# Split ranks, a shorter opening, the causal mask on TensorE and a new order of evictions in a two-block transformer kernel

## The edit

1. Opening: the q and k groups of block 1 move into periods 0 to 3; only tiles 0 to 3 are normalised ahead of the first group, tiles 4 to 7 between groups. The loads of x and of the output weights wait for weights.
2. Ranks: a rank is split into a multiple of 128 and a remainder. The one-hot matrix is 128 wide instead of 512, four tiles to an instruction, and one matmul with 20 columns replaces four with 5.
3. The softmax mask is added by two matmuls of the identity with the mask, not by VectorE.
4. The transposes ("o", "h") come first among the groups of their step, and ScalarE copies their results before the step's exponentials.
5. The W2 groups among the softmax steps ("u") are evicted by VectorE. Selected groups start two steps earlier.
6. The load of the second output weights (fwo) is cut in four, which wait for weighted sums, where it waited for the end of the first block; four gathers wait too.

```diff
-    r = [("qk", blk, 4 * j + i) for i in range(4)] if n >= 4 else []
+    r = [("qk", blk, 4 * j + i) for i in range(4)]
...
+    r = [("o", 0, qt) for qt in range(4) if OP0[qt] - 1 == u]
+    r += [("o", 1, qt) for qt in range(2) if OP1[qt] - 1 == u]
+    if u == 62:
+        r += [("o", 1, 2)]
+    r += [("h", 0, qt) for qt in range(4) if OP0[qt] + 6 == u]
+    r += [("h", 1, qt) for qt in range(2) if OP1[qt] + 6 == u]
+    if 7 <= u < 11:
+        r += [("t", 29 + u, 0), ("t", 29 + u, 1)]
+    r += [SEL_QK[i] for i in range(16) if 11 + i * 20 // 16 == u]
...
-START_QK = [("qk", 0, g) for g in range(4)]
-for _i in range(12):
-    START_QK += [("qk", 1, _i), ("qk", 0, 4 + _i)]
-START_QK += [("qk", 1, g) for g in range(12, 16)]
-START_GROUPS = START_QK + [("v", t, hf) for t in range(4) for hf in range(2)]
+START_QK = [("qk", 0, g) for g in range(16)]
+START_GROUPS = START_QK + [("v", t, hf) for hf in range(2) for t in range(4)]
...
+STEP_U = [_k for _u in range(NU) for _k in step_groups(_u) if _k[0] == "u"]
+
 EV = {}
 _ca = _cv = 0
 for _k in ORDER:
-    if _k[0] in ("op", "t"):
+    if _k[0] in ("op", "t") or _k in STEP_U:
...
+                if 4 <= m < 9:
+                    e.wait_ge(s_wqk[3 * m - 10], 16)
+                elif 9 <= m < 11:
+                    e.wait_ge(s_wv[1], 16)
                 if 8 <= m < 11:
-                    e.wait_ge(s_g, GI[("qk", 1, 8)] + 1)
+                    e.wait_ge(s_xln, 3)
...
-                if g < 6:
-                    e.wait_ge(s_x0[(1, 3, 4, 5, 6, 7)[g]], 16)
+                if g < 3:
+                    e.wait_ge(s_x0[g + 1], 16)
...
+            e.wait_ge(s_x0[7], 16)
+            e.wait_ge(s_xl[2], 16)
             e.dma_start(out=wo.c(0, 8192), in_=awo[:, :]).then_inc(s_wo, 16)
...
-            e.wait_ge(s_op, 64)
-            e.dma_start(out=wo.c(0, 8192), in_=fwo[:, :]).then_inc(s_fwo, 16)
-            default_row(31)
             split_gain(31)
             for m in range(36, 40):
                 gather_ln(m)
             for i in range(4):
+                e.wait_ge(s_pv, 2 * i + 1)
+                e.dma_start(out=wo.c(2048 * i, 2048), in_=fwo[:, 2048 * i:2048 * i + 2048]
...
+                e.wait_ge(s_pv, 7 + i)
                 gather(r1, i, i, s_yr[i])
...
-            def one_hot(b, c, buf):
-                k = 16 * b + c
-                if c == 0:
-                    e.wait_ge(s_rank, 15 * (b + 1))
-                if c >= 4:
-                    e.wait_ge(s_pkmm, k - 3)
-                e.tensor_scalar(buf, iota.c(0, 512), rank.c(k, 1), None, ALU.is_equal
+            def split_ranks(b):
+
+                e.wait_ge(s_rank, 15 * (b + 1))
+                asc.up(e.tensor_tensor(rgt.ap(0, (4, 16), (1, 4)),
+                                       rank.ap(16 * b, (1, 16), (0, 4)),
+                                       iota.ap(128, (0, 16), (1, 4)), ALU.is_gt))
+                e.wait_ge(s_as, asc.v)
+                asc.up(e.tensor_reduce(rhi.c(0, 16), rgt.ap(0, (4, 16), (1, 4)),
+                                       mybir.AxisListType.X, ALU.add))
+                e.wait_ge(s_as, asc.v)
+                asc.up(e.scalar_tensor_tensor(rlo.c(0, 16), rhi.c(0, 16), -128.0,
+                                              rank.c(16 * b, 16), ALU.mult, ALU.add))
+                asc.up(e.tensor_tensor(req.ap(0, (4, 16), (1, 4)),
+                                       rhi.ap(0, (1, 16), (0, 4)),
+                                       iota.ap(0, (0, 16), (1, 4)), ALU.is_equal))
+                e.wait_ge(s_as, asc.v)
+
+            def values(b):
+
+                e.wait_ge(s_gsp, 64 * (b + 1))
+                e.tensor_tensor(rval.ap(0, (20, 16), (5, 4), (1, 5)),
+                                idc.ap(80 * b, (5, 16), (0, 4), (1, 5)),
+                                req.ap(0, (4, 16), (1, 4), (0, 5)), ALU.mult
+                                ).then_inc(s_rv, 1)
+
+            def one_hot(q, buf, a):
+
+                e.tensor_tensor(buf.ap(a, (128, 4), (1, 128)),
+                                iota.ap(0, (0, 4), (1, 128)),
+                                rlo.ap(4 * q, (1, 4), (0, 128)), ALU.is_equal
                                 ).then_inc(s_oh, 1)
 
-            def add_picks(first, src, c0, v):
-                e.wait_ge(s_pkmm, v)
-                if first:
-                    pkc.up(e.tensor_copy(pk.c(0, 20), src[:, c0:c0 + 20]))
...
+            def take_picks(b, src, c0):
+                e.wait_ge(s_pkmm, 16 * (b + 1))
+                pkc.up(e.tensor_copy(pk.c(0, 20), src[:, c0:c0 + 20]))
...
-            for m in range(1, 8):
+            for m in range(1, 4):
                 x_stats(m)
                 x_shift(m - 1)
                 if m >= 2:
                     keep_turned(m - 2)
-            x_shift(7)
-            phi(START_QK[0])
-            keep_turned(6)
-            phi(START_QK[1])
+            x_shift(3)
+            keep_turned(2)
+            keep_turned(3)
+            for i, key in enumerate(START_QK):
+                phi(key)
+                if i in (5, 8, 11, 14):
+                    x_stats(4 + (i - 5) // 3)
+                if i in (6, 9, 12, 15):
+                    x_shift(4 + (i - 6) // 3)
+                if i in (9, 12, 15):
+                    keep_turned(4 + (i - 9) // 3)
...
+                if n == 18:
+                    split_ranks(0)
+                    values(0)
+                    for q in range(3):
+                        one_hot(q, gm, 512 + 512 * q)
+                if n == 19:
+                    e.wait_ge(s_rkp, 18)
+                    one_hot(3, oh4, 0)
...
                 both = score_pair[u % 2][:, 0:1024].rearrange("p (a b) -> p a b", b=512)
-                e.tensor_tensor(both[:, :, w - 128:w], both[:, :, w - 128:w],
-                                mask.ap(0, (0, 2), (1, 128)), ALU.add
-                                ).then_inc(s_mx, 1)
-                e.wait_ge(s_mx, u + 1)
                 e.tensor_reduce(nm.c(k, 2), both[:, :, 0:w], mybir.AxisListType.X,
                                 ALU.max, negate=True).then_inc(s_nm, 1)
...
+            def keep_up(key):
+                b, c = key[1], key[2]
+                e.wait_ge(s_g, GI[key] + 1)
+                e.tensor_copy(act[b].c(c * 512, 512, n=CF[c]),
+                              pj[BANK[GI[key]]][0:CF[c], 0:512]).then_inc(s_evv, 1)
...
-            for c in range(16):
-                one_hot(1, c, gm.c(512 * (c % 4), 512))
-            add_picks(True, pj[2], 48, 32)
+            split_ranks(1)
+            one_hot(0, gm, 0)
+            values(1)
+            for q in range(1, 4):
+                one_hot(q, gm, 512 * q)
+            take_picks(1, pj[2], 48)
...
+                turns = [k_ for k_ in step_groups(u) if k_[0] in ("o", "h")]
+                for key in turns:
+                    evict(key)
                 if u >= 2:
                     exps(u)
...
-            def pick(b, c, buf, dst, c0):
-                k = 16 * b + c
-                e.wait_ge(s_oh, k + 1)
+            def pick(b, c, dst, c0):
+                e.wait_ge(s_oh, 4 * b + c // 4 + 1)
                 if c == 0:
-                    e.wait_ge(s_gsp, 64 * (b + 1))
-                for rc in range(4):
-                    ins = e.matmul(dst[:, c0 + 5 * rc:c0 + 5 * rc + 5],
-                                   buf.c(buf_at(b, c) + rc * 128, 128),
-                                   idc.c(5 * k, 5), start=False, stop=True,
-                                   skip_group_check=True)
-                ins.then_inc(s_pkmm, 1)
-
-            def buf_at(b, c):
+                    e.wait_ge(s_rv, b + 1)
                 if b == 0:
-                    return 512 + 512 * (c % 4) if c % 4 < 3 else 0
-                return 512 * (c % 4)
+                    buf, a = (gm, 512 + 128 * c) if c < 12 else (oh4, 128 * (c - 12))
+                else:
+                    buf, a = gm, 128 * c
+                e.matmul(dst[:, c0:c0 + 20], buf.c(a, 128), rval.c(20 * c, 20),
+                         start=False, stop=True, skip_group_check=True
+                         ).then_inc(s_pkmm, 1)
...
-                    turn_x(4)
-                    turn_x(5)
-                if i in (1, 2):
-                    turn_x(5 + i)
+                if i in (9, 12, 15, 18):
+                    turn_x(4 + (i - 9) // 3)
...
                 for i in range(2):
-                    ins = e.matmul(
+                    e.matmul(
                         score_bank[u % 2][i][:, 0:128 * (qt + 1)],
                         qk.c(qk_at(b, True, qt, pair), 128, p0=64 * i, n=64),
                         qk.ap(qk_at(b, False, 0, pair), (1024, qt + 1), (1, 128),
-                              p0=64 * i, n=64), start=True, stop=True)
+                              p0=64 * i, n=64), start=True, stop=False,
+                        skip_group_check=True)
+                for i in range(2):
+                    ins = e.matmul(
```

(98 more changed lines are left out.)

62 lines of the change are left out of this document (22 added, 40 removed).

## The computation

```python
# block A: causal linear attention on every token
qkv = layernorm(x) @ w_qkv.T;  q, k = elu(q) + 1, elu(k) + 1
S += k (x) v;  z += k;  o = (q S) / max(q z, 1e-6)      # token by token
x1 = x + layernorm(o @ w_out.T)
# block B: mixture of depths on y = layernorm(x1)
idx = top_k(y @ w_router, 512)        # of 2048 tokens
h = rmsnorm(y[idx]);  att = softmax(causal(q k.T / 8)) v
x_attn = att @ W_out.T;  h2 = rmsnorm(y[idx] + x_attn)
x_ff = (silu(h2 @ W1.T) * (h2 @ W2.T)) @ W3.T           # 2730 wide
y[idx] += x_attn + x_ff;  out = x1 + layernorm(y)
```

## Baseline

| what | value |
|---|---|
| time, median of 3 runs | 1121.57 us (1121.25 to 1229.38) |
| the profiled execution's own time | 1119.91 us, span 1118.4 us |
| busy in the span | PE 961.8 us, DVE 708.1 us, ACT 572.0 us, POOL 248.8 us |
| PE busy at 0 to 25 us | 4.94 us, DMA share 0.88 |
| PE busy at 25 to 50 and 50 to 75 us | 22.80 and 24.84 us, DMA share 1.05 and 0.98 |
| PE busy at 75 to 115 us | 35.87 us, DMA share 0.36 |
| PE busy at 115 to 200 us | 71.31 us, granted clock 0.88 |
| PE busy at 200 to 400 us | 194.84 us, granted clock 1.00 |
| PE busy at 600 to 700 us | 70.03 us, granted clock 0.85 |
| PE busy at 700 to 800 us | 79.72 us (41.01 and 38.71), granted clock 0.95 and 0.97 |
| PE busy at 800 to 900 us | 73.52 us (35.99 and 37.53), granted clock 0.83 and 0.86 |
| one-hot compares (L884) at 600 to 720 us | 16 on DVE, 7.3 us |
| mask additions (L1004) at 670 to 905 us | 62 on DVE, 26.6 us, 429 ns each |

### One profiled run, no edit

One profiled execution on the slowest core, in us unless ns is written; L12 is line 12 of the kernel. 1 busy time (PEld: TensorE's weight loads), 2 busy tenths in 40 slices (PEclk: granted clock), 3 DMA queues, 4 the chain that ended last, 5 costly groups with the idle time before them and its releaser, 6 DMA issues.

```text
span 1118.4 us, 22434 instructions; the slowest of 8 cores (1112.0 to 1118.4 us)
## 1 busy us (share of the span) xinstructions
PE 961.8 (86%) x6612; PEld 481.9 (43%) x6724; DVE 708.1 (63%) x1592; ACT 572.0 (51%) x1199; POOL 248.8 (22%) x597
## 2 busy tenths in 40 slices
PE   2998689999999999999989882788487799999993
PEld 1444345545545455454444441444233344444441
DVE  5434668888889899988877766565555210332443
ACT  4664447667666676675645434565555343332211
POOL 2000113323323233233444231100100030140101
PEclk9999789999999999999999995899799799999997
DMA  8992345445356454343557546566873269661011
GB/s 209 167 208 57 98 124 140 109 128 143 105 124 149 108 124 123 93 107 105 138 118 148 138 78 150 118 102 117 161 100 59 47 94 163 96 138 64 38 57 57
DMA packets 135206, 128.62 MB, mean 115 GB/s; under 512 B 106118, under 2 KB 106630, under 8 KB 134320
## 3 DMA queue, kind: packets, MB, share of 16 engines
q1 hardware_dynamic: 116688, 76.60, 28.0%
q0 software_dynamic: 17824, 50.33, 23.9%
q10 hardware_dynamic: 576, 0.24, 0.1%
HBM read 114.56 MB, written 20.97 MB: 121 GB/s over the span
## 4 chain that ended last, share of the span: by engine, by line
PE 67%; DVE 12%; issue 9%; ACT 7%; DMA 3%; DVEq 1%; POOL 0%; ACTq 0%; POOLq 0%; SPq 0%
PE pj L1474 18%; PE pj L1532 13%; PE pj L1482 9%; PE pOO L1562 8%; PE pj L1516 3%; PE pj L1805 3%; PE pXY L1549 2%; PE pOO L1805 2%; PE pXY L1805 2%; DMA arena<-arena 1%; DVE arena L1008 1%; ACT arena L1356 1%; PE pOO L1621 1%; DVE arena L710 1%; DVE arena L764 1%
## 5 line engine op out<-in xcount | busy, mean ns | idle before, releaser
L1474 PE MATMUL pj<-arena 128*128 128x512 bf16 x1236 | 288.0, 381 | 10.9 <-issue 3.2
L1474 PEld LDWEIGHTS pj<-arena 128*128 128x128 bf16 x1280 | 119.5, 98 | 145.0 <-issue 11.3
L1532 PE MATMUL pj<-arena 128*128 128x512 bf16 (+1 forms) x686 | 159.4, 388 | 12.6 <-ACT arena L1236 7.1
L1482 PE MATMUL pj<-arena 128*128 128x512 bf16 x630 | 152.8, 389 | 1.8 <-issue 0.9
L1562 PE MATMUL pOO<-arena 128*128 128x512 bf16 x484 | 116.1, 380 | 6.6 <-issue 3.2
L764 DVE TENSOR_TENSOR arena<-pXY,arena 128x512 bf16<-128x512 f32 x128 | 82.1, 684 | 53.0 <-PE pXY L1549 52.2
L1532 PEld LDWEIGHTS pj<-arena 128*128 128x128 bf16 (+1 forms) x704 | 68.1, 99 | 97.0 <-issue 22.0
L753 DVE SCALAR_TENSOR_TENSOR arena<-arena 128x512 bf16<-128x512 f32 x128 | 85.9, 687 | 32.7 <-ACT arena L1195 32.7
L1482 PEld LDWEIGHTS pj<-arena 128*128 128x128 bf16 x640 | 61.7, 100 | 70.7 <-issue 6.9
L1114 DVE TENSOR_TENSOR arena<-arena 128x512 bf16<-128x512 f32 (+1 forms) x44 | 30.4, 692 | 91.0 <-ACT arena L1243 89.0
L1194 ACT ACTIVATE arena<-pj 128x512 f32<-128x512 f32 x128 | 76.0, 594 | 19.6 <-PE pj L1474 17.9
(11 more groups left out here) (192 smaller groups left out, 1556.6 us busy)
## 6 DMA issues: line engine op xcount, KB each, us to landing
arena<-x_in SPq DMA_DIRECT2D x64, 512.0 KB, 4.2
out<-arena SPq DMA_DIRECT2D x32, 512.0 KB, 2.9
arena<-w POOLq DMA_DIRECT2D x23, 256.0 KB, 5.5
arena<-w POOLq DMA_DIRECT2D x10, 512.0 KB, 5.8
arena<-w POOLq DMA_DIRECT2D x5, 1024.0 KB, 22.8
arena<-aqk POOLq DMA_DIRECT2D x16, 256.0 KB, 10.3
arena<-fqk POOLq DMA_DIRECT2D x16, 256.0 KB, 7.2
arena<-av POOLq DMA_DIRECT2D x2, 1024.0 KB, 26.4
```

Of the source, the lines that this page charges most:

```text
L1474: r = e.matmul(dst[:, 0:512], wa.c(key[2] * 1024 + k * 128, 128), xlnT.c(base + k * 512, 512), start=(k == 0), stop=(k == 7))
L1482: r = e.matmul(dst[:, 0:512], xlnT.c(base + k * 512 + (key[1] % 4) * 128, 128), wa.c(16384 + key[2] * 4096 + k * 512, 512), start=(k == 0) ...
L1532: r = e.matmul(dst[0:m, 0:512], src.c(a + k * m, m), xlnT.c(b * 4096 + k * 512, 512), start=(k == 0), stop=(k == 7))
```

## Forecast, written ahead of the run

The prediction took TensorE to bound most of the kernel (busy 962 of 1118 us), with the change acting where it waits. Terms 15 + 8 + 5 + 12 = 40 us, from 1121.6 to about 1081 us; predicted 1080 us, range 1062 to 1102 us.

## Measured

Run time went down by 2.9%.

The changed kernel takes 1089.5 us (median of 4 runs, 1086.74 to 1090.28), the kernel before 1122.6 us on the same chip (median of 4; three of them took 1121.25 to 1123.55 us): ratio 0.9705, 95% interval 0.9679 to 0.9731, faster by 33 us. The profiled execution took 1086.74 us, its span is 1085.2 us. Rows of before come from core 2 and rows of after from core 7, the slowest of each.

A forecast was written before the change was run, and what follows sets the result against it.

The forecast's parts named there:

- The mechanism: Periods 0 to 3: sixteen groups moved there remove 12 us of TensorE's waits for VectorE's residual; steadier work restores part of the clock.
- 15 us forecast: Opening and periods 0 to 3: 18 us gained by moved groups, turns and clock, less 3 for weights needed sooner.
- 8 us for holding back the second output weights: End of the periods: of 13.6 us of transposes on the chain, 8 us go once the 4 MB load is held back.
- that the waits for transposes by DMA stay: Softmax steps: TensorE's waits for transposes by DMA, 10.1 us, remain as they were.
- Split ranks: 5 us forecast: Rank selection: sixteen 7.3 us one-hot compares become four and some small ones, 96 picks go; 5 us in both sequences together.
- Softmax steps: 12 us forecast: Softmax steps: mask off VectorE, earlier copies and VectorE evictions take 20 us off waits, 8 us back; 12 us net.
- The mask matmuls, put at 8 us: Softmax steps: adding the mask on TensorE costs it about 8 us of new small matmuls, an estimate.

## Afterwards

### Why the prediction was right in the total and wrong in some of its terms

The forecast was 1080 us in a range of 1062 to 1102 us. Measured were 1089.5 us against 1122.6 us, a ratio of 0.9705 (0.9679 to 0.9731). It had four terms, 15 + 8 + 5 + 12 = 40 us, where 33 were measured. In what follows "the mean of the cores" is that of the eight spans; it was 1116.4 us before and 1082.3 us after.

**Main cause: sixteen dense groups moved from the opening into periods 0 to 3.** A group is 8 matmuls of 512 columns. With the whole opening part of the change alone, the kernel took 1101.3 against 1121.9 us. With the rest of the change kept and only these sixteen groups put back into the opening, it took 1113.3 and 1116.2 us, 25 us above the changed kernel. The mechanism was the one forecast. Periods 0 to 3 held two groups each, and TensorE waited 12.4 us in them for VectorE to add the residual and ran at a granted clock of 0.82, a mixture of its two levels, 1.2 and 2.4 GHz. With six groups each the wait is gone and the clock is 1.00: 28 us of groups (sixteen at 1.73 us) left the opening, and the periods grew by only 5.4 us. With the groups put back, the same 12.4 us and a clock of 0.81 returned. The Trainium skill, page "TensorE: Matmul & The Clock Gate", Part 1, puts it as "the default state is throttled, and activity releases the throttle"; by that rule, the trace agrees, with TensorE busy for 49.9 of 67.0 us at 0.82 and for 68.9 of 72.4 us at 1.00.

**The size of that term: 15 us forecast, 20 measured (15 to 25 by the interval, 22.0 by the mean of the cores).** The forecast added 12 us for the wait and 6 us for turning tiles 4 to 7 between groups, and took off 3 us for later weights. It named the clock but gave it nothing in the sum, and it read 0.88 from a longer window where these periods had 0.82; the higher clock is worth about 8.7 us of the 27.7 us of groups, an estimate, and idle time took 13.6 us. The turns gave nothing that is seen on balance: with them kept and the groups put back, period 4 began at 166.6 us, against 164.3 us before. The weights cost 2.2 us of waits.

**The term that failed: 8 us for holding back the second output weights.** The forecast read 13.6 us of transposes on the chain, saw a 4 MB load start at the same moment (it was issued 4.0 us earlier, at 659.67 us), and let 8 us of it go. With this load and the gathers issued as before, the changed kernel took 1086.6 us, 3 us less and not more; by the mean of the cores it took 4.0 us less, and the ranges of the executions do not touch. Cut in four and tied to the weighted sums, the load falls among transposes that the steps depend on; the chain then holds 18.5 and 14.4 us of transposes, and TensorE waits 28.6 us for them, against 21.8 us with the load as before. The step that failed is to treat a held-back transfer as removed. On the Trainium skill's page "DMA: Bandwidth & Descriptors", section "SWDGE vs HWDGE vs iDMA", DMAs issued from GpSimd and those issued from SP, transposes among them, run on the same DMA engines; the trace is in line with it, but no run here separates shared engines from another cause.

**The second step that failed: that the waits for transposes by DMA stay.** The forecast left them as they were, with 10.1 us. All of them together were 16.8 us before and are 28.6 us after (mean of the cores). With the mask back on VectorE they are 20.6 us, with the ranks as before 19.7 us: time saved by these two comes back in good part as waits for transposes.

**Split ranks: 5 us forecast, 3 to 4 measured, 2.5 by the mean of the cores.** With the ranks as before the kernel took 1092.5 us; the intervals overlap, but all its executions are above those of the changed kernel. The stretch from the first scores to the first weighted sum was 4.7 us longer and the next one 3.4 us shorter. That a sooner selection meets the same transfers sooner is likely and not shown.

**Softmax steps: 12 us forecast, about 10 measured, about 8 by the mean of the cores, shared otherwise.** With the order of evictions as before the kernel took 1097.2 us (7.9 us more by the mean of the cores): the transposes first in their step, their copies ahead of the exponentials and the evictions by VectorE are worth 6 to 8 us, the second largest part of the gain. TensorE waits 9.1 us for the results that these free, where it waited 17.7 us before and 14.5 us with this part undone. With the mask on VectorE the kernel took 1092.6 us, 3 to 4 us more, not clear of the noise, and nothing more by the mean of the cores (1082.2 against 1082.3 us). So 26.6 us less work on VectorE brought next to nothing: the waits of scores, output projections and W2 groups fell by 7.5 us and those for transposes rose by 8.0 us. With the mask on TensorE the steps behind the first output projection are 5.4 us shorter, the stretch from the first weighted sum to it 7.1 us longer. The mask matmuls, put at 8 us, are listed with 19.6 us.

The terms, each from its own run, give 20 + 7 + 4 + 4 - 3 = 32 us of the 33. That this closes so well is in part luck: by the mean of the cores the same terms give 22.0 + 7.9 + 2.5 - 0.1 - 4.0 = 28.3 of 34.1 us, the first measured on the kernel before and the others on the changed one. That the forecast was 9 us too low in its time comes mostly from the held-back load, which counts for 11 us (8 forecast, -3 measured), softened by the larger opening, 5 us. So the forecast is near partly because two misses point opposite ways. Open are some 6 us by the mean of the cores, among them the earlier start of the selected groups, which no run undid, and why the transposes take back what the mask gives.

### What to carry to other kernels

Work that one stage does in bulk and the next has idle time for is worth moving, and its price is read from the stage that receives it: count its waits and its granted clock first. A transfer that is postponed comes down on something else; look for what runs then, and whether that is on the chain. Where a second wait stands beside the one that is shortened, as the 16.8 us for transposes did here, expect it to grow, and do not count the saved time twice. In steps bound by a ring of engines, the order in which one engine serves its results can be worth more (6 to 8 us here) than taking work off another (26.6 us of it brought 0 to 4 us).

### What the runs showed of the hardware

- The 128 small mask matmuls are listed with 19.6 us of TensorE's busy time, where I had estimated 8 us. They overlap in part: at a mean of 239 ns each, 128 of them one after the other would take 30.6 us. The rows of after, by line:

```profile
L1770 PE MATMUL pXY<-arena 128*128 128x128 bf16 x64 | 9.8, 239 | 0.0
L1770 PE MATMUL pOO<-arena 128*128 128x128 bf16 x64 | 9.8, 239 | 0.0
```

- With sixteen groups of 8 matmuls more in periods 0 to 3 their granted clock was 1.00 in place of 0.82, and the stretch grew by 5.4 us for 27.7 us of groups. With the groups moved out again the clock was 0.81.
- In the softmax steps TensorE waited 28.6 us for DMA transposes in the changed kernel and 21.8 us with the load of the output weights issued in one piece before the steps (means of the cores).
- Cores with the same program and the same amount of data drift apart. The first scores of period 0 began between 96.4 and 99.7 us before and between 67.1 and 72.1 us with the opening alone; period 4 began between 161.8 and 166.7 us before, and between 138.1 and 147.8 us with the opening alone. The DMA share of the opening is 0.93 there in place of 0.80 on the slowest core; that this is the cause is not shown. The metric takes the slowest core, so part of what the mean gains is lost: 22.0 us by the mean, 20.6 us by the metric.
